# Down product and norm of tile 12 moved behind gate and up of tile 15

**Trace summary.** The page is one execution under the profiler, slowest core; times in us unless marked ns, Lnnn a source line. Parts: engine busy times, 40 slices in busy tenths (PEclk is TensorE's granted clock), DMA queues, the critical chain, the costliest instruction groups (busy, mean ns, idle before and its releaser), DMA issues.

```text
span 297.7 us, 5158 instructions; the slowest of 8 cores (295.2 to 297.7 us)
## 1 busy us (share of the span) xinstructions
PE 272.8 (92%) x1873; PEld 254.3 (85%) x1873; DVE 222.2 (75%) x495; ACT 161.5 (54%) x344; POOL 158.1 (53%) x158
## 2 busy tenths in 40 slices
PE   6699978799789999999999999999999889999963
PEld 5587858698678989899999989989999889999952
DVE  0268769878777685969597685875658989989893
ACT  2335546354654757485673937729355365555443
POOL 3027999984404174856559363480464544445512
PEclk9979999999999999999999999999999999999999
DMA  4880010101000000000000000000000000000001
GB/s 102 227 278 4 0 36 3 35 2 35 0 2 1 3 9 0 2 10 0 2 9 3 26 0 2 26 2 25 6 0 26 20 18 20 18 18 23 31 22 55
DMA packets 9196, 8.21 MB, mean 28 GB/s; under 512 B 1553, under 2 KB 8914, under 8 KB 9170
## 3 DMA queue, kind: packets, MB, share of 16 engines
q1 hardware_dynamic: 8352, 7.87, 8.9%
q10 hardware_dynamic: 818, 0.00, 0.1%
HBM read 5.31 MB, written 2.10 MB: 25 GB/s over the span
## 4 chain that ended last, share of the span: by engine, by line
PE 58%; DVE 22%; POOL 8%; ACT 4%; DMA 3%; issue 3%; SPq 0%; DVEq 0%; ACTq 0%; POOLq 0%
PE psS L1216 10%; PE psS L1220 9%; PE psS L1217 9%; PE psO L1216 6%; PE psO L1220 6%; PE psO L1217 6%; DMA y_in<-in_L_attn_y_all 3%; DVE chunk_max L1093 2%; PE psA L1354 2%; PE psA L1403 2%; ACT probs L844 2%; DVE hamax L1004 2%; DVE ffn L1048 2%; POOL ffn L473 1%; PE psB L1354 1%
## 5 line engine op out<-in xcount | busy, mean ns | idle before, releaser
L1216 PE MATMUL psO<-v_hi,pT_hi 128*128 128x256 f32 x136 | 39.6, 291 | 1.2 <-DVE pT_lo L983 1.2
L1220 PE MATMUL psO<-v_hi,pT_lo 128*128 128x256 f32 x136 | 38.4, 283 | 0.0
L1217 PE MATMUL psO<-v_lo,pT_hi 128*128 128x256 f32 x136 | 38.4, 282 | 0.0
L439 POOL TENSOR_TENSOR xq<-xq,xscale 128x256 f32<-128x256 f32 x16 | 10.2, 639 | 49.4 <-DVE xq L433 49.4
L502 POOL TENSOR_TENSOR hq<-ffn,hscale 128x704 f32<-128x704 f32 x15 | 20.9, 1394 | 23.6 <-DVE ffn L484 22.7
L844 ACT ACTIVATE probs<-psS,exp_bias 128x128 f32<-128x128 f32 (+15 forms) x16 | 18.7, 1169 | 26.4 <-DVE exp_bias L1105 26.4
L1216 PE MATMUL psS<-wgu_hi,xT_hi 128*128 128x352 f32 x96 | 31.9, 333 | 0.2 <-DVE xT_lo L994 0.2
L1216 PE MATMUL psS<-yT_hi,qT_hi 128*128 128x512 f32 (+3 forms) x80 | 30.6, 382 | 1.2 <-DVE qT_lo L932 1.2
L1217 PE MATMUL psS<-wgu_lo,xT_hi 128*128 128x352 f32 x96 | 31.0, 323 | 0.0
L1220 PE MATMUL psS<-wgu_hi,xT_lo 128*128 128x352 f32 x96 | 31.0, 323 | 0.0
L473 POOL TENSOR_TENSOR ffn<-ffn,hinv 128x704 f32<-128x704 f32 x15 | 20.9, 1392 | 15.1 <-DVE hinv L1063 15.1
(11 more groups left out here) (220 smaller groups left out, 882.7 us busy)
## 6 DMA issues: line engine op xcount, KB each, us to landing
y_in<-in_L_attn_y_all SPq DMA_DIRECT2D x8, 256.0 KB, 7.6
out<-x SPq DMA_DIRECT2D x16, 128.0 KB, 1.7
hq<-in_L_ffn_w_down SPq DMA_DIRECT2D x1, 704.0 KB, 10.0
ffn<-in_L_ffn_w_gate SPq DMA_DIRECT2D x1, 640.0 KB, 8.2
ffn<-in_L_ffn_w_up SPq DMA_DIRECT2D x1, 640.0 KB, 9.6
hT_x<-hT SPq DMA_DIRECT2D x12, 32.0 KB, 1.8
probs<-in_L_attn_Wq SPq DMA_DIRECT2D x1, 256.0 KB, 3.3
probs<-in_L_attn_Wk SPq DMA_DIRECT2D x1, 256.0 KB, 4.8
```

The source lines that it names most:

```text
L439: eng.tensor_tensor(blocks(xq[:, m % X_SLOTS, :]), blocks(xq[:, m % X_SLOTS, :]), spread(xscale[:, m % 2, :], H // BLOCK), ALU.mult).then_ ...
L1216: pe.matmul(dst, a_hi, b_hi, start=first, stop=False)
L1217: pe.matmul(dst, a_hi, b_lo, start=False, stop=False)
L1220: return pe.matmul(dst, a_lo, b_hi, start=False, stop=last)
```

**Timings so far.**

- time before, median of 3: 301.07 us (299.78 to 302.0)
- profiled execution: 299.53 us, span of the slowest core 297.7 us
- TensorE matmul busy: 272.8 us (92%)
- VectorE busy: 222.2 us (75%)
- ScalarE / GpSimd busy: 161.5 us (54%) / 158.1 us (53%)
- chain that ended last: TensorE 58%, VectorE 22%, GpSimd 8%, ScalarE 4%
- 268.4 to 275.3 us: TensorE busy 6.90 of 6.90 us
- 282.2 to 289.1 us: TensorE 5.22, VectorE 6.59 us
- 289.1 to 297.7 us: TensorE 2.46, VectorE 3.49, ScalarE 3.96 us

**Reference program.**

```python
def fp4_quant_dequant(x):                       # FP4 (E2M1), blocks of 16 along the last dim
    xb = x.reshape(shape[:-1] + (shape[-1] // BLOCK, BLOCK))
    scale = jnp.maximum(jnp.max(jnp.abs(xb), axis=-1, keepdims=True) / 6.0, 1e-12)
    xn = xb / scale
    idx = jnp.searchsorted(_MID, jnp.abs(xn))
    q = _GRID[idx] * jnp.sign(xn) * scale
    return q.reshape(shape)

def fp4_linear(x, w):
    return jnp.einsum('bsk,nk->bsn', fp4_quant_dequant(x), fp4_quant_dequant(w))

def attention(y_all):                           # (8, 2048, 256), causal, one head of 256
    q = (y_all @ Wq + bq) / sqrt(256)
    k, v = y_all @ Wk + bk, y_all @ Wv + bv
    w = jax.nn.softmax(causal(jnp.einsum('bqd,bkd->bqk', q, k)), axis=-1)
    return jnp.einsum('bqk,bkd->bqd', w, v) @ Wo + bo

def ffn(x):                                     # w_gate, w_up (704, 256), w_down (256, 704)
    h = jax.nn.silu(fp4_linear(x, w_gate)) * fp4_linear(x, w_up)
    return fp4_linear(h, w_down)

x = _layernorm(x + attention(x))
x = _layernorm(x + ffn(x))
```

**Modification.** The down product of tile 12 leaves slot 23 and is issued in slot 24, behind gate and up of tile 15 and just ahead of the down product of tile 13. The norm of tile 12 on VectorE moves from slot 24 to behind the scaling of h of tile 15 in slot 25; the norms of tiles 13 and 14 both come in slot 26 behind the split of h of tile 15. On ScalarE the norms and results of tiles 12, 13 and 14 stand in slot 26 behind the copies of h of tile 15, each result right behind its centring. So that nothing is overwritten, h of tile 13 is turned into another buffer (unused columns of yT), the residuals of tiles 13 and 15 go into z1, and the last three down products have banks of their own: psC and the first two banks of psS.

```diff
--- before.py
+++ after.py
@@ -26,6 +26,7 @@
 KH = H // P
 TILES = SEQ // P
 LAST = TILES - 1
+LATE = LAST - 3
 CHUNK = 4
 ROWS = CHUNK * P
 CHUNKS = TILES // CHUNK
@@ -320,7 +321,26 @@
 
         def down_bank(tile):
 
-            return (psC if tile == LAST - 1 else psO)[:, 0:H]
+            bank = {LAST - 2: psC, LAST - 1: score_bank(0), LAST: score_bank(1)}.get(tile, psO)
+            return bank[:, 0:H]
+
+        def down_behind(tile):
+
+            return tile == LATE
+
+        def h_turned(tile):
+
+            if tile == LATE + 1:
+                return yT_hi[:, 0, 0:KD * P], yT_lo[:, 0, 0:KD * P]
+            return hT_hi, hT_lo
+
+        def residual_buffer(tile):
+
+            return z1 if tile > LATE and tile % 2 else nz2
+
+        def residual_read(tile):
+
+            return tile - 1 if tile > LATE else tile
 
         def h_cut(tile):
 
@@ -764,7 +784,7 @@
             def copy_h(tile, a):
                 act.wait_ge(turned_h, after(tile, 2, a + 1))
                 bank, cols = h_bank(tile, a)
-                act.activation(hT_hi[:, cols], bank, ACT.Copy).then_inc(hT_hi_set, 1)
+                act.activation(h_turned(tile)[0][:, cols], bank, ACT.Copy).then_inc(hT_hi_set, 1)
 
             def size_of_h(tile):
                 wait(act, *h_at(tile, 1))
@@ -791,7 +811,7 @@
             def centre2(tile):
                 wait(act, ln2, after(tile, 3))
                 wait(act, x2_done, after(tile - 2))
-                act.activation(c2[:, tile % 2, :], nz2[:, :], ACT.Identity, scale=-1.0, bias=mv2(tile)[:, 0:1]).then_inc(c2_set, 1)
+                act.activation(c2[:, tile % 2, :], residual_buffer(tile)[:, :], ACT.Identity, scale=-1.0, bias=mv2(tile)[:, 0:1]).then_inc(c2_set, 1)
 
             def result(tile):
                 wait(act, rstd_set, roots_at(tile + LN2 + LEAD))
@@ -883,7 +903,9 @@
                     copy_h(m5, 0)
                     copy_h(m5, 1)
                 if m5 == LAST:
-                    norm2(s - 1)
+                    for at in range(s - 2, s + 1):
+                        norm2(at)
+                        result(tile_at(at, LN2))
                 m2 = tile_at(s + 1, GATE)
                 if m2 is not None:
                     copy_x(m2)
@@ -893,9 +915,9 @@
                     size_of_x(m)
                 if m3 is not None:
                     gated(m3)
-                if m6 is not None and m4 != LAST:
+                if m6 is not None and (m6 < LATE or m6 == LAST):
                     norm2(s)
-                if m7 is not None:
+                if m7 is not None and (m7 < LATE or m7 == LAST):
                     result(m7)
 
             for s in range(SLOTS):
@@ -997,7 +1019,8 @@
             def rest_of_h(tile, a):
                 dve.wait_ge(hT_hi_set, after(tile, 2, a + 1))
                 bank, cols = h_bank(tile, a)
-                dve.tensor_tensor(hT_lo[:, cols], bank, hT_hi[:, cols].bitcast(F32),
+                hi, lo = h_turned(tile)
+                dve.tensor_tensor(lo[:, cols], bank, hi[:, cols].bitcast(F32),
                                   ALU.subtract).then_inc(hT_lo_set, 1)
 
             def block_max(done, src, amax):
@@ -1010,15 +1033,15 @@
                 dve.tensor_scalar(magic, magic.bitcast(F32), 1.5 * SPREAD, None, ALU.max).then_inc(h_magic, 1)
 
             def residual2(tile):
-                wait(dve, c2_set, after(tile - 1))
+                wait(dve, c2_set, residual_read(tile))
                 dve.wait_ge(down_done, after(tile))
-                dve.scalar_tensor_tensor(out=nz2[:, :], in0=nx1[:, tile % N_SLOTS, :], scalar=rstd1(tile),
+                dve.scalar_tensor_tensor(out=residual_buffer(tile)[:, :], in0=nx1[:, tile % N_SLOTS, :], scalar=rstd1(tile),
                                          in1=down_bank(tile), op0=ALU.mult,
                                          op1=ALU.add if h_by_vector(tile) else ALU.subtract).then_inc(ln2, 1)
 
             def stats2(tile):
                 wait(dve, ln2, after(tile, 3, 1))
-                dve.bn_stats(st2[:, :], nz2[:, :]).then_inc(ln2, 1)
+                dve.bn_stats(st2[:, :], residual_buffer(tile)[:, :]).then_inc(ln2, 1)
 
             def moments2(tile):
                 wait(dve, ln2, after(tile, 3, 2))
@@ -1168,7 +1191,13 @@
 
             def step_alone(s):
                 m3, m4, m5, m6 = (tile_at(s, lag) for lag in (GATE, H_QUANT, DOWN_AT, LN2))
-                at_end = m4 == LAST or m5 == LAST
+                at_end = m6 is not None and m6 >= LATE
+
+                def norm(tile):
+                    residual2(tile)
+                    stats2(tile)
+                    moments2(tile)
+
                 if m6 is not None and not at_end:
                     residual2(m6)
                 for m in x_at_slot(s):
@@ -1176,6 +1205,9 @@
                 if m5 is not None:
                     rest_of_h(m5, 0)
                     rest_of_h(m5, 1)
+                if m5 == LAST:
+                    norm(LATE + 1)
+                    norm(LATE + 2)
                 m2 = tile_at(s + 1, GATE)
                 if m2 is not None:
                     rest_of_x(m2)
@@ -1192,10 +1224,9 @@
                 if m4 == LAST:
                     hq_scaled(dve, LAST, slice(0, h_cut(LAST)))
                     hq_scaled(dve, LAST, slice(h_cut(LAST), INNER))
-                if m6 is not None and at_end:
-                    residual2(m6)
-                    stats2(m6)
-                    moments2(m6)
+                    norm(LATE)
+                if m6 == LAST:
+                    norm(LAST)
                 if m3 is not None:
                     gated_product(m3)
                     h_maxima(m3)
@@ -1393,6 +1424,8 @@
                 with_v(s, n - 1)
 
             def turn_h(tile):
+                if down_behind(tile - 1):
+                    pe.wait_ge(hT_lo_set, after(tile - 1, 2))
                 row = hq[:, tile % 2, :]
                 for a in range(2):
                     if a == 0 or tile == LAST:
@@ -1421,6 +1454,7 @@
                 half(tile, up_bank(1), INNER + HALF, ahead).then_inc(up_done, 1)
 
             def down_product(tile):
+                hT_hi, hT_lo = h_turned(tile)
                 wait(pe, hT_lo_set, after(tile, 2, 1))
                 for j in range(KD - 1):
                     js = slice(j * P, (j + 1) * P)
@@ -1555,10 +1589,12 @@
                     pe.wait_ge(h_done, after(m4))
                     up_product(m3)
                 if m5 is not None:
-                    if m5 != LAST - 1:
-
-                        pe.wait_ge(ln2, after(m6 if m5 < LAST else m6 - 1, 3, 1))
-                    down_product(m5)
+                    for m in (m5 - 1, m5) if down_behind(m5 - 1) else () if down_behind(m5) else (m5,):
+                        if m <= LATE:
+                            pe.wait_ge(ln2, after(m - 1, 3, 1))
+                        elif m == LAST - 1:
+                            pe.wait_ge(silu_done, after(LAST))
+                        down_product(m)
 
             for s in range(SLOTS):
                 if alone(s):
```

**Effect.** Slower: a run takes 0.92% more time than it did.

The changed kernel takes 303.57 us (median of 22 runs, 300.89 to 305.78) against 300.92 us for the kernel before in the same comparison; the ratio is 1.0092, 95% interval 1.0068 to 1.0117. That is 2.8 us slower (2.0 to 3.5); the medians differ by 2.65 us, as they count all executions and the ratio leaves out the slow ones. The profiled execution took 304.87 us, its spans run from 295.8 us to 303.0 us over the cores.

The account below looks back on a forecast made before the run. TensorE bounds the kernel from the end of attention; behind the last up product a latency chain of norms over VectorE, ScalarE and GpSimd does. Sum: -0.1 + 1.4 + 0.3 = +1.6 us, or 302.7 us, range 301.0 to 304.2.

Parts of the forecast that it names:

- the earlier gate and up of tile 15: TensorE: gate and up come about 0.5 us earlier, but VectorE sets the following product h; at best 0.1 us won.
- the late turn of h of tile 14: TensorE: a second down product moves this turn by about 1.6 us, and tile 15's rounding on VectorE by about 1.4.
- the row of norms on ScalarE: ScalarE, very end: three tiles centred and scaled in a row, about 1.5 us each, adding about 0.3 us.
- the slack: VectorE: some 0.2 us to spare at the split of tile 14, ahead of the rounding of tile 15.
- The way to the other side: VectorE, free of norm 12, delivers tiles 14 and 15 0.5 us earlier and the late turn finds slack: 300.5 us.

**Why the prediction was right, and where its sum was too small.**

The prediction was 302.7 us, slower by 1.6 us, in three terms: 0.1 us won by the earlier gate and up of tile 15, 1.4 us lost by the late turn of h of tile 14, 0.3 us lost by the row of norms on ScalarE. It measured 303.57 us at a ratio of 1.0092 (1.0068 to 1.0117), inside the range of 301.0 to 304.2. The direction was right and so were the two costs in kind; each was booked too small. The time came within 1% of the kernel before, as was thought most likely, but only just, and the interval reaches beyond.

**The main cause.** The second down product ahead of the turn of h of tile 14. With that turn alone put between the two down products, the time from the start of the product h of tile 14 on VectorE to the end of the span (the stretch, mean of the eight cores) fell from 25.28 to 23.60 us, that is by 1.68 us; before the change it was 22.99 us. The opposite trial agrees: with down product 12 in its old place and all else changed, the stretch was 23.75 us. The second cause is the row of norms on ScalarE, 0.7 to 0.8 us.

**What TensorE gained was hardly usable: right in size.** The prediction said that h of tile 13 would arrive too late for the freed TensorE, leaving 1.6 us idle and gate and up of tile 15 only 0.5 us earlier, and that VectorE, busy itself, would win 0.1 us at best. TensorE idled 1.56 us and turned tile 13 0.43 us earlier; VectorE started the product h of tile 15 0.09 us earlier. It had said too that VectorE and not TensorE set the start of that product. The two were nearly level: the second half of the rounding of tile 14 starts 5.75 us behind the product h of tile 14 in every case, and the product followed at 6.56 us with the earlier gate and up, but at 6.65 us in the kernel before and with down product 12 alone in its old place. So before the change TensorE held it, by 0.09 us. At the end of the span the gain was about 0.1 us (23.75 against 23.60 us, with cores that differ by 0.2 us).

**The late turn: right in kind, too small.** The prediction let the turn of h of tile 14 move by 1.6 us and took 0.2 us of slack off it. TensorE spent 2.16 us on the second down product and reached it 0.41 us earlier, so the turn moved by 1.75 us, from 8.54 to 10.29 us behind the product h of tile 14. The rounding of tile 15 went from 10.92 to 12.51 us, by 1.59 us, which leaves 0.16 us for the slack. The prediction's 2.16 - 0.5 is 1.66 and was rounded down to 1.6. The 0.1 us won on VectorE is no separate term in it, since the rounding waits for the late split and not for what VectorE did before; the prediction subtracted it once more. It so had 1.4 - 0.1 = 1.3 us where the trace shows 1.59.

**ScalarE's row: the term that missed its size most.** The prediction had about 1.5 us for a tile on ScalarE, which is what the trace shows (1.50 us), but only 0.3 us for what it adds before the last result. From the end of the last moments to the end of the span it was 3.87 us before and 4.64 us after, 0.77 us more. On the profiled core VectorE delivers the moments of tiles 13, 14 and 15 at 296.15, 297.20 and 298.36 us, 2.21 us for two steps, while ScalarE, which waits 0.41 us for each root, needs 2 x 1.50 us. It falls behind at both steps, by 3.0 - 2.2 = 0.8 us; the prediction's 0.3 us is less than either step adds (0.45 and 0.34 us). Taking the row apart and giving the last two results buffers of their own brought the stretch from 25.28 to 24.55 us, which confirms 0.73 us.

**The sum in the trace.** 1.68 + 0.73 - 0.15 = 2.26 us against the measured 25.28 - 22.99 = 2.29 us. Here 1.68 us is counted from the kernel with the early turn, which has the gain of 0.15 us, so that the gain stands as a term of its own. With the early turn, the row apart and the buffers together the stretch was 22.84 us, 0.15 us under that of before. The ratio stands for 2.8 us with an interval of 2.0 to 3.5 us, so the stretch explains it within its uncertainty, and whether any of the other 0.5 us is real stays open.

Each stretch is from one execution. The spans of all executions, averaged over the eight cores, are a second measure. Over the kernel before they were longer by 0.62 us with the early turn alone (the stretch says 0.61), by 2.15 us with the centrings alone drawn ahead (2.22), by 0.48 us with both (0.49) and by 1.60 us with the centrings ahead and more result buffers (1.56). They agree less well with down product 12 alone in its old place (0.49 against 0.76 us) and with all three together (0.07 us longer against 0.15 us shorter). The head of the program varies from execution to execution and gives each of these means a standard error of 0.1 to 0.2 us, so they confirm the two costs and say nothing of the parts of 0.1 us.

**The way to the other side** that the prediction named, tiles 14 and 15 coming 0.5 us earlier on VectorE, did not happen. VectorE started the rounding of tile 14 at 4.82 us behind the product h of that tile, as before: it waited 1.08 us for ScalarE's size of tile 14, in place of 0.34 us, so removing a norm from that slot gave nothing to it. Tile 15 won the 0.09 us above.

**What to carry to other kernels.**

Near the end of a pipeline, work put off to fill or free an engine must not stand ahead of what feeds the longest remaining chain: 2.16 us of work off that chain, put ahead of one turn on it, cost 1.68 us, though TensorE had idle time both before and after. Where the next tile's data arrive by another engine, look at when they arrive before counting the freed time: of the 2.16 us freed TensorE could use 0.43 us, and VectorE behind it 0.09 us. And when norms are bunched, compare the pace of the engine that feeds with the one that follows, tile by tile; the difference counts once for every step, and when it is taken away the next limit may lie close below, here by 0.07 us, a buffer still being stored.

**What was not expected.**

With each centring drawn ahead of the result before it, so that ScalarE waits for no root, the stretch lost 0.07 us in place of 0.8. The result of tile 15 goes to the buffer of the result of tile 13, and that was held until its store had landed, 1.69 us in the chain of waits. With buffers of their own for the last two results it lost 0.73 us. In the changed kernel itself the wait does not show, since the results of tiles 13 and 15 start 3.0 us apart (297.29 and 300.29 us on the profiled core), and in the kernel before they start 2.8 us apart (292.24 and 295.02 us).

The cores reach the last stretch with a spread of 7.2 us in the profiled execution of the changed kernel and 2.6 us in that of before, with the same order of work up to there. In the changed kernel the slowest core was granted 0.66 of TensorE's full clock from 10 to 20 us and 0.91 from 20 to 60 us, the fastest 1.00 in both; whether that is all of the spread stays open. From there on they agree within 0.1 us in the changed kernel and 0.2 us in that of before. The slowest core's time thus carries a good part of noise from the head, which is why parts of under 1 us were read from the stretch and not from the times.
